# TensorE takes the step's scores ahead of the output products where a block's output accumulation opens

**Profile.** How to read it: one execution, slowest core, us unless ns; L and a number is a source line. 1 busy time by engine, 2 the same in 40 slices (tenths; PEclk the granted TensorE clock), 3 DMA queues, 4 the chain that set the end, 5 groups by cost and what they waited for, 6 DMA issues and landing times.

```text
span 586.1 us, 7825 instructions; the slowest of 8 cores (578.2 to 586.1 us)
## 1 busy us (share of the span) xinstructions
PE 426.3 (73%) x2460; PEld 282.1 (48%) x2460; DVE 446.5 (76%) x726; ACT 395.0 (67%) x764; POOL 180.7 (31%) x189
## 2 busy tenths in 40 slices
PE   1359144348331779999669799985979998789996
PEld 1124012124121447666446476653657775557775
DVE  6836998988998869989985979899868855743442
ACT  1058466678652789999749699984877875446662
POOL 1350892957566310305042003154020401300000
PEclk9999999999655699999879799997988999899998
DMA  6410631111300042111000512310054240047310
GB/s 157 111 43 2 201 107 54 55 54 55 93 1 0 0 114 66 54 43 41 13 1 20 124 55 54 55 43 0 1 106 85 62 82 14 1 108 117 74 50 20
DMA packets 24693, 34.22 MB, mean 58 GB/s; under 512 B 5770, under 2 KB 22090, under 8 KB 24522
## 3 DMA queue, kind: packets, MB, share of 16 engines
q1 hardware_dynamic: 23596, 33.46, 22.7%
q10 hardware_dynamic: 1056, 0.26, 0.2%
HBM read 32.42 MB, written 1.28 MB: 57 GB/s over the span
## 4 chain that ended last, share of the span: by engine, by line
PE 35%; DVE 33%; ACT 12%; issue 11%; DMA 5%; POOL 1%; SPq 0%; DVEq 0%; ACTq 0%; POOLq 0%
PE bank L614 17%; PE bank L643 10%; DVE q L1009 4%; DVE ee L1152 3%; DVE rsum L1160 3%; DVE pat L1178 3%; DMA lring<-w_rows 3%; DVE pf L1009 2%; DVE th L1009 2%; ACT ee L810 2%; DVE rmax L1126 2%; ACT ai L796 2%; PE bank L686 1%; DVE uring L1277 1%; ACT ai L824 1%
## 5 line engine op out<-in xcount | busy, mean ns | idle before, releaser
L643 PE MATMUL bank<-w,uring 128*128 128x192 f32 x576 | 114.9, 339 | 0.0
L643 PEld LDWEIGHTS bank<-w,uring 128*128 128x128 f32 x576 | 101.5, 199 | 7.6 <-issue 1.7
L614 PE MATMUL bank<-tT,w1h 128*128 128x384 f16 x384 | 98.5, 340 | 5.4 <-ACT lring L785 2.6
L926 POOL TENSOR_SCALAR ee<-ee,rs 128x187 f32<-128x187 f32 x96 | 55.5, 596 | 151.8 <-DVE rs L1164 151.7
L614 PE MATMUL bank<-tT,w1l 128*128 128x384 f16 x384 | 97.9, 338 | 0.0
L1281 DVE SCALAR_TENSOR_TENSOR uring<-lring,uring 128x384 f32<-128x384 f32 x96 | 55.0, 573 | 30.0 <-ACT lring L787 22.1
L785 ACT ACTIVATE lring<-bank,lift 128x384 f32<-128x384 f32 x96 | 55.5, 578 | 28.8 <-PE bank L614 21.6
L614 PE MATMUL bank<-tT,w1hR 128*128 128x384 f16 x192 | 65.0, 338 | 0.0
L704 ACT ACTIVATE uring<-bank 128x384 f32<-128x384 f32 x96 | 46.4, 483 | 24.6 <-PE bank L614 24.5
L787 ACT ACTIVATE lring<-lring,roof 128x384 f32<-128x384 f32 x96 | 59.1, 615 | 3.1
L796 ACT ACTIVATE ai<-ai,nmax 128x187 f16<-128x187 f16 x144 | 51.6, 440 | 10.7 <-DVE nmax L1009 10.7
(11 more groups left out here) (181 smaller groups left out, 811.1 us busy)
## 6 DMA issues: line engine op xcount, KB each, us to landing
lring<-w_rows SPq DMA_DIRECT2D x96, 96.0 KB, 4.1
wring<-w_rows SPq DMA_DIRECT2D x96, 96.0 KB, 3.6
lring<-in_w SPq DMA_DIRECT2D x4, 768.0 KB, 4.7
uring<-in_w SPq DMA_DIRECT2D x4, 768.0 KB, 4.7
w<-in_w SPq DMA_DIRECT2D x1, 2304.0 KB, 9.8
x<-in_x SPq DMA_DIRECT2D x8, 192.0 KB
ee<-in_wqk SPq DMA_DIRECT2D x1, 960.0 KB, 7.2
out<-res SPq DMA_DIRECT2D x8, 96.0 KB
```

Source lines behind the costliest of these rows:

```text
L614: last = mm(ps[:, 0:COLS], w[:, col:col + 128], T[:, j, :], start=n == 0, stop=n == 4)
L643: last = mm(o, slot_cols(u[t3 % RING][:, :], s), w2[:, t3, :], start=False, stop=t3 == TILES - 1, skip_group_check=True)
L926: last = G.tensor_scalar(ee[:, i, :], ee[:, i, :], rs4[:, i:i + 1], 1.0, ALU.mult, ALU.mult)
```

**Timings so far.**

- median of 3 runs: 587.68 us (585.62 to 590.28)
- profiled execution: 587.95 us, span 586.1 us on its slowest core (core 5)
- spans of the 8 cores: 578.2 to 586.1 us
- TensorE matmuls busy: 426.3 us, 73%
- VectorE busy: 446.5 us, 76%
- ScalarE busy: 395.0 us, 67%
- GpSimd busy: 180.7 us, 31%
- chain that ended last: PE 35%, DVE 33%, ACT 12%, issue 11%, DMA 5%

**Reference program.**

```python
h = _L0_tok_ref(x, w)                     # softmax pooling of row pairs, 375 -> 187 rows of 192
h = h + _L0_attn_ref(_layernorm(h), ...)  # 12 heads of 16, quantized, log-int softmax
h = h + _L0_ffn_ref(_layernorm(h), ...)
# inside _L0_ffn_ref: 16 experts, top 4 of each token weighted by full_w
h = jnp.einsum('th,ehf->tef', t, w1) + b1
h = _swiglu(h)
y = jnp.einsum('tei,eih->teh', h, w2) + b2
out = jnp.einsum('teh,te->th', y, full_w) * K
```

**Modification.** The w2 and b2 products move into a function `outputs`. In all steps but one it is called where they stood. In the step in which the first tile of a block is accumulated (step 18), it is called at the end of the step instead, behind the scores, attention values and pattern transposes of that step. Waits and operations are the same; only their order on TensorE differs.

```diff
--- before.py
+++ after.py
@@ -591,6 +591,24 @@
                         last = nc.tensor.transpose(slot_cols(B_M[0:EXPERTS, 0:COLS], s), gw[:, s, :], id32[:])
                     last.then_inc(c_wT_ps.sem, 1)
 
+            def outputs(k, t):
+                b3, t3 = ffn_at(k, t - Y_LAG)
+                if runs(b3):
+                    if t3 == 0:
+                        pe.wait_ge(*d_out.at(b3 - 1))
+                        pe.wait_ge(*c_wT.at(b3, 0))
+                        for s in range(3):
+                            o = (B_Y0, B_Y1)[s // 2][:, 192 * (s % 2):192 * (s % 2) + 192]
+                            mm(o, slot_cols(wT32[b3 % 2], s), b2[:],
+                               start=s != 1, stop=False, skip_group_check=True)
+
+                    pe.wait_ge(*d_act.at(b3, t3))
+                    for s in range(3):
+                        o = (B_Y0, B_Y1)[s // 2][:, 192 * (s % 2):192 * (s % 2) + 192]
+                        last = mm(o, slot_cols(u[t3 % RING][:, :], s), w2[:, t3, :], start=False,
+                                  stop=t3 == TILES - 1, skip_group_check=True)
+                    last.then_inc(d_y_ps.sem, 1)
+
             def body(k, par):
                 for t in range(STEPS):
                     d, f = ffn_at(k, t)
@@ -627,22 +645,8 @@
                         pe.wait_ge(*d_v.at(d, f - 1))
                         products(B_L, c0 + 384).then_inc(d_l_ps.sem, 1)
 
-                    b3, t3 = ffn_at(k, t - Y_LAG)
-                    if runs(b3):
-                        if t3 == 0:
-                            pe.wait_ge(*d_out.at(b3 - 1))
-                            pe.wait_ge(*c_wT.at(b3, 0))
-                            for s in range(3):
-                                o = (B_Y0, B_Y1)[s // 2][:, 192 * (s % 2):192 * (s % 2) + 192]
-                                mm(o, slot_cols(wT32[b3 % 2], s), b2[:],
-                                   start=s != 1, stop=False, skip_group_check=True)
-
-                        pe.wait_ge(*d_act.at(b3, t3))
-                        for s in range(3):
-                            o = (B_Y0, B_Y1)[s // 2][:, 192 * (s % 2):192 * (s % 2) + 192]
-                            last = mm(o, slot_cols(u[t3 % RING][:, :], s), w2[:, t3, :], start=False,
-                                      stop=t3 == TILES - 1, skip_group_check=True)
-                        last.then_inc(d_y_ps.sem, 1)
+                    if ffn_at(k, t - Y_LAG)[1] != 0:
+                        outputs(k, t)
 
                     for b, n in scores_at(k, t):
                         h = n // 2
@@ -685,6 +689,9 @@
                             w0 = (3 * i + s) * PAIRS
                             last = nc.tensor.transpose(slot_cols(B_PT[0:PAIRS, 0:COLS], s), words[:, w0:w0 + PAIRS], id32[:])
                         last.then_inc(v_pt_ps.sem, 1)
+
+                    if ffn_at(k, t - Y_LAG)[1] == 0:
+                        outputs(k, t)
 
             pe.wait_ge(ld_pe.sem, 16 * 4)
             bodies(pe, body)
```

**After the run.** The kernel now needs 0.84% more time.

The changed kernel takes 592.78 us (median of 8 runs, 590.94 to 595.24); the kernel before, on the same chip, 588.24 us (584.39 to 590.28). The ratio is 1.0084, with a 95% interval of 1.0052 to 1.0116: 4.5 us slower, clear of the noise, and inside the range that was forecast. The forecast median was 589.8 us, so the loss is about twice the size that was named.

The account below looks back on a forecast made before the run. The chain of waits was taken to run through TensorE's products at the openings of blocks 0 and 1. Losses of 2 + 1 = 3 us, 2 us counted on 587.7 after VectorE's part; predicted 589.8 us, range 586.2 to 593.2.

Parts of the forecast that it names:

- Only two places change: Step 18: one pair of score matmuls passes the output products, only at the openings of blocks 0 and 1.
- The earlier score gains nothing: Block 0 opening: ScalarE takes the score only at 220.62, so having it earlier gains nothing.
- The rival that the earlier score would save about 1 us: VectorE's softmax work absorbs the delay; earlier score and longer unbroken TensorE work save about 1 us: 586.7 us; no separate chance.
- The next gated product would start about 2.5 us later at block 0: Block 0 opening: 2.5 us of products no longer fill the score's wait; after ScalarE's slack, 1.5 to 2.5 us count.
- About 1 us at block 1: Block 1 opening: b2 and w2 products end near 335.1 instead of 333.7, less 0.3 us: about 1 us later.
- One microsecond of the three: VectorE-bound stretches behind the openings may take back part of the 3 us sum, so 2 us are counted.

**Why the prediction was right in direction and place, and half the size.**

Main cause of the 4.5 us (592.78 us beside 588.24 us). In the step in which a block's output accumulation opens, the moved score has to wait until ScalarE has read the score before it, and ScalarE does that behind six shift activations (2.16 us). With the change the b2 and w2 products stand behind that waiting score instead of filling the wait, and TensorE takes them, and then the next gated product, only after it. At the opening of block 0 the gated product started 4.58 us behind the score, and 0.28 us before the change. With the same new order but the score put into a free bank, so that it has no such wait, the kernel took 590.34 us beside 589.56 us for the kernel before (ratio 1.0013, 0.9972 to 1.0054), and the two openings took 18.6 and 20.1 us against 18.3 and 20.3 before and 21.9 and 22.1 with the change. That was tried; it is not only argued.

The forecast's range was wide enough (about 3.5 us to either side) to hold this time near its upper end although its sum had the loss at half; that the range held says little for the size.

Point by point, with an opening taken from the maximum of the scores to the next product `ee` on VectorE:

- Only two places change, the openings of blocks 0 and 1, since the step has no attention values or transposes and later blocks have no scores left. This held. Moving block 0 alone gave 21.8 us at its opening (18.3 before the change) and 20.8 us at block 1 (20.3 before); moving block 1 alone gave 22.1 us there and 18.9 us at block 0.
- The earlier score gains nothing. This held: in the changed kernel ScalarE used it 3.3 us after it was made (219.50 to 222.79 on core 5). The rival that the earlier score would save about 1 us fell with it.
- The next gated product would start about 2.5 us later at block 0, of which 1.5 to 2.5 us count. This step failed in size: the gated product started 4.3 us later relative to the score. The prediction priced the moved products by the 1.24 us that each took before, at full clock. But the granted clock falls to half where the score is let go, and the old order had made the products ahead of that. Behind the score they took 2.28 and 2.29 us. ScalarE's slack absorbed part. At equal granted clock (0.83 over the 20 us) the opening takes 21.9 us in the new order and 19.2 us in the old: 2.7 us.
- About 1 us at block 1. The order's own part held: 0.9 us at equal clock (22.0 against 21.1 us). The prediction had read those products at the lower clock already (1.63 and 2.29 us), which is why this term was sized well.
- The clock's own part was missing from the sum. In the changed kernel every core spent about 6.8 us or more at half rate at each opening. In the kernel before only one of eight did at block 0 and four at block 1; the others spent 3.4 us. That adds 0.9 us at each opening between the two profiled executions. At block 0 the longer stretch goes with the order (all 32 cores of four kernels with the new one, 9 of 24 with the old, 3 of 8 with the new one and the score freed of its wait); why stays open. At block 1, 31 of 40 cores with the old order had it too, so a part of the 0.9 us there is the luck of one execution.
- One microsecond of the three was taken off because VectorE's work might hide it. At the openings VectorE hid none of it: its wait for ScalarE ahead of `ee` grew from 0.50 to 4.09 us on core 5 at block 0, as much as the opening did. Of the 5.4 us at the openings 4.0 us reached the mean span of the cores and 4.5 us the time; where the rest went was not traced.

Sum: 2.7 + 0.9 for the order and 0.9 + 0.9 for the clock make 5.4 us at the openings of the two profiled executions (4.8 us when the openings are averaged over all kernels with either order); the time grew by 4.5 us (ratio 1.0084, 1.0052 to 1.0116). Most of the chance was put on a change within 1%, and the ratio lies there.

A second theory, that the long idle wait itself puts the clock down and so doubles the products, was tried and fell. With TensorE kept busy by 11 extra thirds of the b2 product (idle 0.83 us instead of 4.81), the clock fell at the same place, the products took 2.18 and 2.29 us, and the opening 21.7 us on seven cores (24.2 us on the eighth). Whether the change would cost anything if the opening ran at full clock stays open. Extra work earlier, meant to move the half-rate stretch away, left it where it was.

TensorE's order explains why a waiting score holds back products that could run. The Trainium skill, "PSUM — Partial Sum Buffer", section "Engine vs sequencer instructions", says that matmuls start and complete in program order. The trace agrees: the products, which in the kernel before had started 4.28 us ahead of that score (213.04 and 217.32 us), now started right behind it, at 219.79 us behind 219.50 us.

**What to carry to other kernels.**

On an engine that works in order, an instruction that carries a late wait is best placed behind all work that is ready; before moving one forward, look at when its own releaser comes and at what the engine does in that gap. Here 2.5 us of ready matmuls had filled a part of a wait of 4.8 us at no cost. Price moved work at the clock of the place that it goes to, not of the place that it leaves, and if an early start is wanted, take the wait away first, here with a bank that is free in that step. Even that gained nothing here (590.34 beside 589.56 us), since ScalarE did not use the score before its turn.

**What the runs showed of the hardware that was not expected.**

TensorE's granted clock fell to half between 214.8 and 222.7 us on every core of all eight kernels (read in stretches of 0.5 us), whatever TensorE did just before: on core 5 0.6 us behind an idle time of 1.9 us (before), within one of 4.8 us (after), and, in the run with extra products, on core 0 in a stretch with TensorE busy for 4.00 of 4.00 us. It then stayed at half, 1.2 instead of 2.4 GHz, with TensorE fully busy (0.50 from 221 to 225 us on core 5 of the kernel after):

```profile
221.00:225.00 4.00, 4.00 (x13) 2.93 (x12) 3.86 (x4) 2.28 (x7) 0.00 (x0) 0.50 0.07 25
```

The Trainium skill, "TensorE: Matmul & The Clock Gate", Part 1, describes the half rate as the state of an idle engine, released by activity. By that rule filling the idle time should have kept the full clock; the run with the filler does not agree (products at 2.18 and 2.29 us instead of 1.24), and the measurement decides. What sets the moment of the fall was not found. In the kernel before, the cores that spent 3.4 us more at half rate were longer by some 1.0 us at the opening of block 0 (19.3 against 18.3 us, core 7 against core 5) and by 1.6 us at that of block 1 (21.1 against 19.5 us). That is a part of why cores with equal work differ.
